# One register load for two items on TensorE, from a combined table read at partition 127

## The diff under test

The two tables are put side by side in one, with the tile's column and the expert's column of an item next to each other. TensorE loads four registers, both addresses of two items, by one call, placed between the hidden matmuls and the output matmuls of every second item, and without the runtime bounds checks of the loads before. All engines that load registers (TensorE, VectorE, SyncE) read them from partition 127 of the tables where they read partition 0 before; all partitions hold the same numbers.

```diff
+    PLACES = 2
-        tile_col = sb("tile_col", [P, NS], I32)
-        expert_w = sb("expert_w", [P, NS], I32)
+        place = sb("place", [P, NS, 2], I32)
@@ SyncE
-                    e = sp.value_load(expert_i[0:1, bass.ds(i, 1)], min_val=0, max_val=E - 1)
+                    e = sp.value_load(expert_i[P - 1:P, bass.ds(i, 1)], min_val=0, max_val=E - 1)
@@ VectorE
-                v.tensor_scalar(expert_w[:, :], expert_no[:, :], float(E - 1), float(DF), ALU.min,
+                v.tensor_scalar(place[:, :, 1], expert_no[:, :], float(E - 1), float(DF), ALU.min,
                                 ALU.mult).then_inc(expert_w_ready, 1)
-                v.tensor_scalar(tile_col[:, :], item_tile[:, :], float(NL - 1), float(P), ALU.min,
+                v.tensor_scalar(place[:, :, 0], item_tile[:, :], float(NL - 1), float(P), ALU.min,
                                 ALU.mult).then_inc(tiles_ready, 1)
-                    col = dve.value_load(tile_col[0:1, bass.ds(i, 1)], min_val=0, max_val=(NL - 1) * P)
+                    col = dve.value_load(place[P - 1:P, bass.ds(i, 1), 0], min_val=0, max_val=(NL - 1) * P)
@@ TensorE
-                def column(i):
-                    return pe.value_load(tile_col[0:1, bass.ds(i, 1)], min_val=0, max_val=(NL - 1) * P)
-
-                def hidden(i, col):
+                def places(i):
+                    n = min(PLACES, NS - i)
+                    _, v = nc.values_load_multi_w_load_instructions(
+                        place[P - 1:P, i:i + n, :].rearrange("p i a -> p (i a)"), engines=[mybir.EngineType.PE],
+                        min_val=0, max_val=(NL - 1) * P,
+                        skip_runtime_bounds_check_because="the table is clamped where it is written")
+                    for k in range(n):
+                        at[i + k] = v[2 * k], nc.s_assert_within(v[2 * k + 1], 0, (E - 1) * DF, ...)
+
+                at = {}
+
+                def hidden(i):
...
-                        last = mm(..., xgT[:, bass.ds(col, P)],
+                        last = mm(..., xgT[:, bass.ds(at[i][0], P)],
...
                 def output(i, r):
-                    col = pe.value_load(expert_w[0:1, bass.ds(i, 1)], min_val=0, max_val=(E - 1) * DF)
+                    col = at[i][1]
...
                 def step(i):
-                    if i + 1 < NS:
-                        col = column(i + 1)
                     if i + 2 < NL:
                         transposed_rows(i + 2)
                     if i + 1 < NS:
-                        hidden(i + 1, col)
+                        hidden(i + 1)
+                    if i + 2 < NS and (i + 2) % PLACES == 0:
+                        places(i + 2)
                     if i:
                         output(i - 1, (i - 1) % RING)

-                col = column(0)
+                places(0)
```

More of the change, by code:

```diff
@@ L1053, in experts @@
                     pe.wait_ge(w2_in, 16)
-                def column(i):
-                    return pe.value_load(tile_col[0:1, bass.ds(i, 1)], min_val=0, max_val=(NL - 1) * P)
-                def hidden(i, col):
+                def places(i):
[5 more added lines that the diff above has]
+                    for k in range(n):
+                        at[i + k] = v[2 * k], nc.s_assert_within(v[2 * k + 1], 0, (E - 1) * DF, skip_runtime_bounds_check_because="the table is clamped where it is written")
+                at = {}
+                def hidden(i):
                     r, q = i % RING, i % WEIGHTS
@@ L1064, in hidden @@
                     for c in range(FC):
-                        last = mm(h_bank(r)[:, c * P:(c + 1) * P], w1b[:, q, c * P:(c + 1) * P], xgT[:, bass.ds(col, P)],
+                        last = mm(h_bank(r)[:, c * P:(c + 1) * P], w1b[:, q, c * P:(c + 1) * P], xgT[:, bass.ds(at[i][0], P)],
                                   start=True, stop=True)
@@ L1091, in step @@
                     if i + 1 < NS:
-                        hidden(i + 1, col)
+                        hidden(i + 1)
+                    if i + 2 < NS and (i + 2) % PLACES == 0:
+                        places(i + 2)
                     if i:
                         output(i - 1, (i - 1) % RING)
-                col = column(0)
+                places(0)
                 transposed_rows(0)
-                hidden(0, col)
+                hidden(0)
                 transposed_rows(1)
```

## The program it belongs to

```python
def ffn(x, Wg, W1, b1, W2, b2):
    gate_logits = einsum('bsd,de->bse', x, Wg)
    top_w, top_i = top_k(gate_logits, 2)
    top_w = softmax(top_w)
    w = einsum('bske,bsk->bse', one_hot(top_i, 8), top_w)
    results = 0
    for i in range(8):
        h = gelu(einsum('bsd,df->bsf', x, W1[i]) + b1[i])
        results += w[..., i:i + 1] * (einsum('bsf,fd->bsd', h, W2[i]) + b2[i])
    return results

x = x + 0.5 * ffn(layernorm(x), Wg, W1, b1, W2, b2)
x = x + linear_attention(layernorm(x))     # 16 heads of 8, prefix sums over the tokens
x = x + 0.5 * ffn(layernorm(x), Wg, W1, b1, W2, b2)
```

## Baseline

| | before |
|---|---|
| median of 3 runs | 359.44 us (357.6 to 359.57) |
| profiled execution | 359.42 us |
| its span | 357.7 us |
| TensorE matmuls busy | 312.9 us, 87% |
| TensorE weight loads busy | 251.7 us, 70% |
| VectorE busy | 220.1 us, 62% |
| ScalarE busy | 148.3 us, 41% |
| GpSimd busy | 192.1 us, 54% |
| chain that ended last | TensorE 64%, VectorE 16%, DMA 8%, issue 6% |
| of it, hidden matmuls (L1065) | 23% |
| of it, output matmuls (L1074) | 20% |

### Its profile

One profiled execution on the slowest core, in us unless ns is written; L12 is line 12 of the kernel. 1 busy time (PEld: TensorE's weight loads), 2 busy tenths in 40 slices (PEclk: granted clock), 3 DMA queues, 4 the chain that ended last, 5 costly groups with the idle time before them and its releaser, 6 DMA issues.

```text
span 357.7 us, 8307 instructions
## 1 busy us (share of the span) xinstructions
PE 312.9 (87%) x2043; PEld 251.7 (70%) x2048; DVE 220.1 (62%) x601; ACT 148.3 (41%) x451; POOL 192.1 (54%) x243
## 2 busy tenths in 40 slices
PE   1986799999999996798999999568999999999975
PEld 0952499888888885466677776324888888888854
DVE  5989544444444442869999999998344444444414
ACT  1208346555443230334454553483455554342200
POOL 6040754577775450366677778205745777754510
PEclk9999699999999999899999999667999999999997
DMA  7630755565565216100000000016665555652056
GB/s 217 171 119 2 221 165 157 151 171 168 153 168 157 83 40 188 56 0 0 3 0 3 0 2 31 25 64 183 172 179 144 157 170 165 170 165 89 31 143 224
DMA packets 24630, 40.29 MB, mean 113 GB/s; under 512 B 4113, under 2 KB 8337, under 8 KB 24594
## 3 DMA queue, kind: packets, MB, share of 16 engines
q1 hardware_dynamic: 20498, 31.43, 31.0%
q0 software_dynamic: 4096, 8.40, 7.5%
HBM read 32.48 MB, written 7.34 MB: 111 GB/s over the span
## 4 chain that ended last, share of the span: by engine, by line
PE 64%; DVE 16%; DMA 8%; issue 6%; POOL 2%; ACT 2%; SPq 0%; DVEq 0%; POOLq 0%; ACTq 0%
PE banks L1065 23%; PE banks L1074 20%; PE banks L1083 5%; PE banks L1188 4%; DMA y_back<-xn_rows,src_row 3%; DVE prod L925 3%; DVE local L929 3%; DMA y_back<-y_rows 2%; PE banks L995 2%; PE banks L1128 2%; PE banks L1164 2%; DVE beats L685 1%; POOL kv L436 1%; DMA y_rows<-y_back,pair_row 1%; ACT rows_sb L570 1%
## 5 line engine op out<-in xcount | busy, mean ns | idle before, releaser
L828 DVE TENSOR_TENSOR h_pre<-banks,w1b 128x512 f32<-128x512 f32 x78 | 54.0, 692 | 70.1 <-PE banks L1065 68.4
L1065 PE MATMUL banks<-rows_sb,w1b 128*128 x624 | 90.2, 288 | 3.3 <-issue 1.5
L405 POOL DMA_INDIRECT y_back<-xn_rows,src_row x64 | 61.8, 966 | 57.7 <-issue 23.4
L1065 PEld LDWEIGHTS banks<-rows_sb,w1b 128*128 128x128 f32 x624 | 76.6, 193 | 12.6 <-issue 7.3
L1074 PE MATMUL banks<-w,h_act 128*128 x624 | 83.9, 277 | 0.5 <-issue 0.2
L413 POOL DMA_INDIRECT y_rows<-y_back,pair_row x64 | 62.8, 981 | 38.4 <-DVE y_back L840 28.1
L1074 PEld LDWEIGHTS banks<-w,h_act 128*128 128x128 f32 x624 | 75.9, 192 | 1.5 <-issue 1.2
L543 ACT ACTIVATE h_act<-h_pre 128x512 f32<-128x512 f32 x78 | 48.5, 622 | 27.0 <-DVE h_pre L828 27.0
L840 DVE SCALAR_TENSOR_TENSOR y_back<-banks,own_item,y_back 128x128 f32 x78 | 27.3, 351 | 32.3 <-PE banks L1074 30.6
L535 ACT COPY rows_sb<-banks 128x128 f32<-128x128 f32 x64 | 17.1, 267 | 70.9 <-PE banks L1083 69.8
L436 POOL TENSOR_TENSOR kv<-qk,vx 128x1024 f32<-128x1024 f32 x16 | 31.5, 1970 | 17.2 <-DVE qk L865 17.2
(11 more groups left out here) (203 smaller groups left out, 435.1 us busy)
## 6 DMA issues: line engine op xcount, KB each, us to landing
w1b<-in_W1b SPq DMA_DIRECT2D x78, 258.0 KB, 2.8
y_back<-y_rows SPq DMA_DIRECT2D x16, 256.0 KB, 5.7
xn_rows<-rows_sb SPq DMA_DIRECT2D x8, 256.0 KB, 2.4
x<-in_L_attn_x SPq DMA_DIRECT2D x4, 256.0 KB, 3.6
y_back<-xn_rows,src_row POOLq DMA_INDIRECT x64, 3.0
y_rows<-y_back,pair_row POOLq DMA_INDIRECT x64
out<-x SPq DMA_DIRECT2D x4, 256.0 KB, 2.3
w_attn<-in_W_attn SPq DMA_DIRECT2D x1, 256.0 KB
```

What stands on the lines that cost most here:

```text
L405: g.indirect_dma_start(out=xg[:, n, :], out_offset=None, in_=xn_rows[f][:, :], in_offset=bass.IndirectOffsetOnAxis(ap=src_row[:, n:n + 1], ...
L828: v.tensor_tensor(h_pre[:, r, :].rearrange("p (c n) -> p c n", c=FC), h_bank(r).rearrange("p (c n) -> p c n", c=FC), w1b[:, q, DF:DF + FC] ...
L1065: last = mm(h_bank(r)[:, c * P:(c + 1) * P], w1b[:, q, c * P:(c + 1) * P], xgT[:, bass.ds(col, P)], start=True, stop=True)
```

## Measured

Faster: a run takes 6.3% less time than it did.

| | before | after |
|---|---|---|
| median | 359.5 us (355.94 to 360.72, 10 runs) | 336.35 us (333.46 to 338.32, 10 runs) |
| ratio to before | | 0.937, 95% interval 0.933 to 0.941 |
| span of the profiled execution | 357.7 us | 334.9 us |
| instructions | 8307 | 7879 |
| TensorE matmuls / weight loads busy | 87% / 70% | 86% / 73% |

TensorE's granted clock is 1.00 in the steady part of both expert stages in both kernels, so the clock plays no part there.

What follows compares the result with a forecast made beforehand. The prediction took TensorE to bound both expert stages, with a gap in its weight loads once per item. Taking 10 us (0.13 us for each of 78 items) from 359.4 us gave 349.4 us, predicted as 349.5 us, range 343 to 358 us.

Steps and rivals of the forecast that it cites:

- the idle time between TensorE's weight loads: Expert stages: TensorE at full clock still shows a weight-load gap once per item, where the next item's column register is loaded.
- the new table and partition 127 would cost nothing: Register loads of the expert stages: reading from partition 127 and the interleaved table should cost nothing.
- a cost that hangs on the place: Expert items: the register load before the transpose is exposed, 0.20 us; the one at the output matmuls is hidden.
- 0.13 us for each of 78 items: Gap before the transposes, both expert stages: at most 15 us, of which the change gains 10 us.
- semaphore waits: Gap before the transposes: part of its 0.20 us is waits on semaphores, which stay, so 0.13 us an item is counted.
- little would be given back to the gathers: GpSimd, expert stages: about 2.5 us per gather and scatter, slower than TensorE, but several gathers ahead, only 14 pairs a stage.
- The strongest way to the other side: Expert items: gap is semaphore waits; four-register load outlasts the lead, 0.1 us at 40 loads, 363 us; slower by over 1%: 0.06.

## Afterwards

### Why the prediction was right in direction and wrong in size

**The main cause.** In the expert stages TensorE's array, which does the matmuls, was waiting for TensorE's sequencer, which steps through the instructions. An item (one tile with one expert) cost the sequencer 2.31 us, filled without a pause of over 0.11 us: two register loads, two bounds checks, the register arithmetic and the semaphore instructions. The array needs 1.90 us for the same item. The change took one and a half loads and both checks out of each item, the sequencer's work fell below the array's, and items went at 1.90 us. With the two bounds checks alone left out the kernel took 336.66 us; with two items' loads merged alone (all checks kept, partition 0) it took 336.38 us; both together take 336.35 us, against 359.5 us before. The halves do not add up, since either of them reaches the array's 1.90 us.

**What held.** The prediction looked for the gain in the idle time between TensorE's weight loads in the expert stages, at full granted clock, and named register loads as its cause. That is where it came from: the two stages got 12.9 and 11.9 us shorter, together more than the 22.8 us by which the span fell. That the new table and partition 127 would cost nothing also held: with every load read from partition 127 and nothing else changed, the kernel took 361.34 us, ratio 1.004 (0.999 to 1.008).

**The step that failed: a cost that hangs on the place.** The prediction saw a gap of 0.20 us ahead of the transposes, where one register load stood, and none ahead of the output matmuls, where the other stood. It concluded that the sequencer runs ahead during the hidden matmuls and not during the output matmuls, that the first load was exposed and the second hidden, and that the change gained by moving the load to the hidden place. This step is wrong: in the steady part the sequencer was only 0.1 us ahead of the array at either place. Moving the load alone disproves it: the kernel took 361.16 us, and the gap moved with the loads, to 0.38 us an item before the output matmuls, with 2.3 us an item as before. Leaving out the check of the supposedly hidden load, where nothing should have been gained, gave 339.83 us. And the kernel after, with its load put back at the supposedly exposed place, took 335.95 us. A gap shows where a sequencer that is late happens to be seen; its size is what the whole item lacks.

**The term that was mis-sized.** The prediction counted 0.13 us for each of 78 items (64 of which have a transpose), 10 us in all, since it took the 0.20 us ahead of the transposes for the whole gap and kept a part of it for semaphore waits. In the steady part an item became 2.31 - 1.90 = 0.41 us shorter. The gap ahead of the transpose was only part of what was missing; the rest stood mostly ahead of the hidden matmuls. The prediction had read those rows: from 60 to 132 us the weight loads of the kernel before stood idle for 4.3 us ahead of the transposes, 5.2 us ahead of the hidden matmuls and 0.7 us ahead of the output matmuls, 10.2 us for some 31 items. That is 0.33 us an item and 26 us for 78, near the 23 us that came; only the 4.3 us were priced. Averaged over all 78 items the two stages gained (12.9 + 11.9) / 78 = 0.32 us, since the first items of a stage ran at 1.90 us before as well, and since some of the gain went to the gathers. The semaphore waits, for which the prediction held 5 us back, are still in the code, and no gap stands ahead of the transposes on their account. The bounds checks, which the diff names, were not priced at all, although they alone are worth the whole 23 us.

**What the trace of before already showed.** The first items of both stages ran at 1.90 us with the same loads at the same places, and slowed to 2.3 us only afterwards. A cost of place would be there in every item. And the sequencer's lead ahead of the output matmuls went 1.54, 1.13, 0.73, 0.24 and 0.11 us in five items of the first stage and stayed at about 0.1 us: a stream that is slower than the array and starts with a lead.

**GpSimd.** The prediction said that little would be given back to the gathers. TensorE's waits for gathered rows rose from 2.2 to 7.4 us over the kernel, so 5 us were. A gather and a scatter take GpSimd about 2.5 us while an item now takes 1.90 us, and the lead of the gathers runs out at the end of each stage's gathering (one wait of 2.1 us at 296.8 us in the second). It was named as a limit and was small beside the gain. It is the largest wait left in the expert stages; no run changed it.

**The strongest way to the other side**, that the gap was semaphore waits and that a load of four registers would outlast the lead, did not come: that load takes 0.344 us against 0.302 us for one register, and the gap is gone with the semaphore waits still in place.

### What to carry to other kernels

Where an engine shows small gaps of "issue" in every turn of a loop, take what its sequencer does in one turn (register loads, checks, register arithmetic, semaphore instructions), from start to start of its records since they leave out the pauses between them, and compare it with the time that the engine needs for one turn when it is not held up: if the sum is the larger, an instruction taken out of the turn gains until the two are level, and moving one gained nothing here. A runtime check behind a register load was nearly as dear as the load here (0.285 us against 0.36 us from start to start), and a load of four registers took 0.04 us longer than a load of one. Look at the first turns after a stall: if they run faster than the rest, a lead is being used up, and their distance is the pace to be had.

### What the runs showed of the hardware

- A TensorE register load from SBUF took 0.302 us for one register and 0.344 us for four (0.332 us from partition 0). From partition 127 a load of one register took 0.312 us.
- Taking out one bounds check (recorded 0.151 + 0.018 us) shortened an item by 0.28 us. From start to start the pair takes 0.285 us, so the durations of these records understate their cost here by 0.11 us for the pair.
- The sequencer can run ahead of the array. In the kernel before, its register instructions for the output matmuls stood 1.54 us ahead of their weight loads at the start of the first stage, and 0.1 us ahead from the fifth item on. With the two checks left out the lead stayed at 1.36 us in the steady part, with the sequencer faster than the array. How many instructions can stand queued was not measured.
